# A graph network on one core: order of the work in the mixture loop, share of row sums outside it, tile padding, and load order in the attention stage

## The diff under test

- The stage before the mixture takes 250 tiles. The hooks are 25 at the start of the mixture (30 before), 120 in super blocks 0 to 4 and 80 in super block 5 (30 before), there over the experts only.
- Every block's tiles are padded to an even number, with tiles whose masks are empty: 1660 tiles instead of 1620. Both tiles of a pair then belong to one block, TensorE sums them in one group of six matmuls, and VectorE adds once for a pair.
- The input layer of the next super block, its gate and its first layer follow all experts of this one, on every engine; only the projections come behind them. The weights in `WORK` that space the hooks change. ScalarE's order is changed in the same way (left out below), and the pieces of the folded weights come at earlier hooks.
- In the attention stage the seven loads of `x` (896 KB each) no longer stand ahead of all steps, but one after each of rounds 0 to 6.
- The pad entries of the pair list are rows spread over the nodes instead of row 0.

```diff
--- before.py
+++ after.py
@@ -52,10 +52,10 @@
 NEAR_MASKS = 10
 LEAD = 3
 BLOCKS_HELD = 10
-ALONE = 300
-FIRST_HOOKS = 30
+ALONE = 250
+FIRST_HOOKS = 25
 HOOKS = 120
-LAST_HOOKS = 30
+LAST_HOOKS = 80
 NOWHERE = 1 << 14
 ER = 125
 EC = E // ER
@@ -70,7 +70,7 @@
 SB = 7
 NSB = NB // SB
 INC = ALONE + 2 * (FIRST_HOOKS + (NSB - 2) * HOOKS + LAST_HOOKS)
-MOST = -(-SB * (-(-E // P) + NB - 1) // (NB - 1))
+MOST = -(-SB * (-(-E // P) + 2 * NB - 1) // (NB - 1))
 TOK = SB * P
 HALF = TOK // 2
 X1, F1 = 8, 512
...
@@ -715,6 +718,10 @@
                 dve.wait_ge(first_found, 1)
                 then(dve.tensor_scalar(first_last[:, :], first_ps[:, :], float(-(-E // P) - 1), None, ALU.min))
                 then(dve.scalar_tensor_tensor(met_cols[:, :], first_last[:, 1:2], 1.0, first_last[:, 0:1], ALU.add, ALU.subtract))
+                then(dve.tensor_copy(met_odd[:, :], met_cols[:, :]))
+                then(dve.tensor_scalar(met_odd[:, :], met_odd[:, :], 1, None, ALU.bitwise_and))
+                then(dve.tensor_copy(met_extra[:, :], met_odd[:, :]))
+                then(dve.tensor_tensor(met_cols[:, :], met_cols[:, :], met_extra[:, :], ALU.add))
                 then(dve.scalar_tensor_tensor(weight[:, :], met_cols[:, :], 64.0, tie[:, :], ALU.mult, ALU.add))
                 dve.tensor_scalar(weights[:, 0, :], keep.ident[0:NB, 0:NB], weight[:, 0:1], None, ALU.mult).then_inc(weights_ready, 1)
                 dve.tensor_scalar(weights[:, 1, :], keep.ident[0:NB, 0:NB], met_cols[:, 0:1], None, ALU.mult).then_inc(weights_ready, 1)
...
@@ -929,7 +936,7 @@
         return (self.turn + rest // RING) * 16 + 16
 
 
-WORK = {"layer": 14, "sum": 10, "turn": 12, "gin": 9, "bias_turn": 10, "bias": 7, "logits": 15, "project": 19}
+WORK = {"layer": 14, "sum": 10, "turn": 8, "gin": 5, "bias_turn": 10, "bias": 7, "logits": 15, "project": 12}
 
 
 class Plan:
@@ -963,11 +970,12 @@
 
 NO_PLAN = Plan([], 0)
 FIRST_PLAN = Plan(gin_spots() + gate_spots() + first_spots(), FIRST_HOOKS)
-PLAN = Plan(sum((expert_spots(u) for u in range(6)), []) + gin_spots() + expert_spots(6)
-            + [("bias_turn", ("bias_turn", n)) for n in range(2)] + [("bias", ("bias", b)) for b in range(7)]
-            + [("layer", ("second", 7, t)) for t in range(4)] + gate_spots() + [("sum", ("sum", 7, b)) for b in range(7)] + first_spots()
+EXPERTS = (sum((expert_spots(u) for u in range(7)), []) + [("bias_turn", ("bias_turn", n)) for n in range(2)]
+           + [("bias", ("bias", b)) for b in range(7)] + [("layer", ("second", 7, t)) for t in range(4)]
+           + [("sum", ("sum", 7, b)) for b in range(7)])
+PLAN = Plan(EXPERTS + gin_spots() + gate_spots() + first_spots()
             + [("turn", ("project_turn", j)) for j in range(4)] + [("project", ("project", b)) for b in range(7)], HOOKS)
-LAST_PLAN = Plan(sum((expert_spots(u) for u in range(6)), []), LAST_HOOKS)
+LAST_PLAN = Plan(EXPERTS, LAST_HOOKS)
 
 
 class Hooks:
@@ -1023,8 +1031,8 @@
 
             pe.wait_ge(near.added, k - 2)
         for n in range(PARTS):
-            last = pe.matmul(sums_ps[at // 2 % 2][:, d * D:(d + 1) * D], near.is_src[:, at % NEAR_MASKS, :],
-                             near.rows[:, at % RING, n * D:(n + 1) * D], start=(n == 0), stop=(n == PARTS - 1))
+            last = pe.matmul(sums_ps[at // 2 % 2][:, 0:D], near.is_src[:, at % NEAR_MASKS, :],
+                             near.rows[:, at % RING, n * D:(n + 1) * D], start=(d == 0 and n == 0), stop=(d == 1 and n == PARTS - 1))
         last.then_inc(near.summed, 1)
@@ -1063,16 +1071,13 @@
         dve, near = self.dve, self.near
         if 2 * h % BLOCKS_HELD == 0:
             self.load(unit, h)
-        for d in range(2):
-            k, at = unit.first(h) + d, unit.place(h, d)
-            if d == 0:
-
-                dve.wait_ge(near.summed, k + 2)
-            if not (isinstance(k, int) and k < 1):
-                dve.wait_ge(near.added, k)
-            here = self.keep.acc[:, bass.ds(self.blocks[2 * h % BLOCKS_HELD + d], 1), :]
-            dve.tensor_tensor(here, self.sums_ps[at // 2 % 2][:, d * D:(d + 1) * D].rearrange("p (b d) -> p b d", b=1), here,
-                              ALU.add).then_inc(near.added, 1)
+        k, at = unit.first(h), unit.place(h, 0)
+        dve.wait_ge(near.summed, k + 2)
+        if not (isinstance(k, int) and k < 1):
+            dve.wait_ge(near.added, k)
+        here = self.keep.acc[:, bass.ds(self.blocks[2 * h % BLOCKS_HELD], 1), :]
+        dve.tensor_tensor(here, self.sums_ps[at // 2 % 2][:, 0:D].rearrange("p (b d) -> p b d", b=1), here,
+                          ALU.add).then_inc(near.added, 2)
 
 
 def first_neighbours(nc, io, keep, near):
...
@@ -1333,11 +1338,10 @@
                             load_next_weights(i * X0 + j * 2 + e, j * 2 + e + 1, j * 2 + e + 2)
                             move_block(j * 2 + e)
                     move_block(SB - 1)
-                    if not last:
-                        load_h(i + 1)
                     load_next_weights(i * X0 + X0 - 2, X0 - 1, None if last else 0)
                     if not last:
                         load_next_weights(i * X0 + X0 - 1, 0, 1)
+                        load_h(i + 1)
                     store_x(i)
 
                 for b in range(SB):
...
@@ -1493,18 +1497,16 @@
                         layer(q, 1, hooks, u)
                         layer(q + 1, 0, hooks, u)
                         sums_of_expert(q, i * S, C_E + u * SB, hooks, u)
-                    if not last:
-                        gin(i + 1, T_H1, i * T, C_G1, i * S, i * 8 + 4, hooks)
                     q = i * X0 + X0 - 2
                     layer(q, 1, hooks, 6)
                     layer(q + 1, 0, hooks, 6)
-                    sums_of_expert(q, i * S, C_E6_LAST if last else C_E6, hooks, 6)
-                    last_biases(i, i * T, T_W_LAST if last else T_W, i * S, C_BO_LAST if last else C_BO, hooks)
+                    sums_of_expert(q, i * S, C_E6, hooks, 6)
+                    last_biases(i, i * T, T_W, i * S, C_BO, hooks)
                     layer(q + 1, 1, hooks, 7)
+                    sums_of_expert(q + 1, i * S, C_E7, hooks, 7)
                     if not last:
+                        gin(i + 1, T_H1, i * T, C_G1, i * S, i * 8 + 4, hooks)
                         gate_logits(i + 1, i * T, T_X1, T_R1, hooks)
-                    sums_of_expert(q + 1, i * S, C_E7_LAST if last else C_E7, hooks, 7)
-                    if not last:
                         first_layer(i + 1, hooks)
                     projections(i, i * T, T_Z_LAST if last else T_Z, i * S, C_P_LAST if last else C_P, i * 8 + (4 if last else 8), hooks)
...
@@ -1822,26 +1823,23 @@
                         q = i * X0 + u
                         split_h2(q, hooks, u)
                         first_and_sums(q, u, i * S, C_E + u * SB, hooks)
-                    if not last:
-                        gin(i + 1, i * S, C_G1, hooks)
                     q = i * X0 + X0 - 2
                     split_h2(q, hooks, 6)
-                    first_and_sums(q, 6, i * S, C_E6_LAST if last else C_E6, hooks, last_weights=last)
+                    first_and_sums(q, 6, i * S, C_E6, hooks, last_weights=last)
                     hooks.upto("bias_turn", 1)
-                    c = C_BO_LAST if last else C_BO
+                    c = C_BO
                     for b in range(SB):
                         add_sum(x_now[:, b, :], i * S, c + b, (b + SB) % 2)
                         hooks.upto("bias", b)
+                    split_h2(q + 1, hooks, 7, last_weights=last)
+                    add_expert(7, i * S, C_E7, hooks)
+                    norm_stats(1, x_now, i * S, C_E7)
                     if not last:
-                        normalize(0, x_next, i + 1, i * T, (T_W_LAST if last else T_W) + 1)
-                    split_h2(q + 1, hooks, 7, last_weights=last)
-                    if not last:
+                        gin(i + 1, i * S, C_G1, hooks)
+                        normalize(0, x_next, i + 1, i * T, T_H1 + 3)
                         split_input(i + 1, hooks)
                         hooks.upto("logits", 1)
-                    c = C_E7_LAST if last else C_E7
-                    add_expert(7, i * S, c, hooks)
-                    norm_stats(1, x_now, i * S, c)
-                    normalize(1, x_now, i, i * T, T_W_LAST + 1 if last else T_R1 + 1)
+                    normalize(1, x_now, i, i * T, T_W + 1 if last else T_R1 + 1)
                     if not last:
                         gate_shifted(i + 1, i * T, T_R1)
                         split_h1((i + 1) * X0, hooks, 7)
@@ -1982,11 +1980,9 @@
                 sp.dma_start(step_edge[:, :], keep.table_dram[0:1, :]).then_inc(tables_in, 16)
                 sp.dma_start(step_block[:, :], keep.table_dram[1:2, :]).then_inc(tables_in, 16)
                 regs = registers(sp, "att_first", ASLOTS)
-                for n in range(NSB):
-                    sp.dma_start(keep.x[:, n * SB:(n + 1) * SB, :],
```

(46 more changed lines are left out.)

## What the kernel has to compute

```python
# 1 neighbour sum and two dense layers
h = segment_sum(ln(x)[src_of_edge], dst_of_edge) + ln(x)
x = x + (h @ W1 + b1) @ W2 + b2
# 2 dense mixture of 8 experts, softmax gate per node
y = ln(x)
w = softmax(y @ Wr + br)
for e in range(8):
    h = relu(bn(y @ W1[e] + b1[e]))
    h = relu(bn(h @ W2[e] + b2[e]))
    x += w[:, e] * (h @ Wo[e] + bo[e])
# 3 attention over edges, 4 heads of 64
f = ln(x)
z = leaky_relu(a1[dst] + a2[src])
x = x + relu(segment_sum(softmax_by_dst(z) * (f @ W_fc)[src], dst) + f @ W_res)
# 4 experts: 2 of 8, the same two for all nodes, gelu, hidden 512, layer norm
x = x + ln(moe(ln(x)) + ln(x))
return x
```

## The kernel as it stood

| | |
|---|---|
| time, median of 3 runs | 5662.21 us (5655.88 to 5664.83) |
| time of the profiled execution | 5650.67 us |
| its span | 5648.9 us |
| PE / PE weight loads | 4028.8 us (71%) / 3270.2 us (58%) |
| VectorE (DVE) | 3753.3 us (66%) |
| ScalarE (ACT) | 2061.3 us (36%) |
| GpSimd (POOL) | 3373.3 us (60%) |
| mean granted TensorE clock | 0.78 of full speed |
| indirect gathers of the neighbour sum | 1620, 1604.2 us busy |
| indirect gathers of the attention | 1664, 1633.4 us busy |
| HBM traffic | 770 MB, 136 GB/s over the span |

### Profiler output for the unedited kernel

One profiled execution on the slowest core, in us unless ns is written; L12 is line 12 of the kernel. 1 busy time (PEld: TensorE's weight loads), 2 busy tenths in 40 slices (PEclk: granted clock), 3 DMA queues, 4 the chain that ended last, 5 costly groups with the idle time before them and its releaser, 6 DMA issues. The chain is left out here.

```text
span 5648.9 us, 100156 instructions
## 1 busy us (share of the span) xinstructions
PE 4028.8 (71%) x20273; PEld 3270.2 (58%) x20274; DVE 3753.3 (66%) x11373; ACT 2061.3 (36%) x5999; POOL 3373.3 (60%) x3366
## 2 busy tenths in 40 slices
PE   0114665888888888879886777777777777774598
PEld 0112223666666666767675666666666666663498
DVE  8995444777767677776445666666666666663576
ACT  2210000424333342435453444444444444442454
POOL 0213776777777777775005777777777777774300
PEclk9555556989989898999896777677767777775799
DMA  2103555666666666665116666666666666668100
GB/s 76 40 28 83 156 155 155 185 177 189 189 178 194 172 198 174 195 185 155 44 48 180 157 157 158 156 157 156 158 155 157 158 156 157 155 153 84 43 20 26
DMA packets 547568, 780.39 MB, mean 138 GB/s; under 512 B 198308, under 2 KB 414731, under 8 KB 547143
## 3 DMA queue, kind: packets, MB, share of 16 engines
q0 software_dynamic: 184064, 544.81, 36.5%
q1 hardware_dynamic: 363204, 232.08, 16.8%
HBM read 731.35 MB, written 38.76 MB: 136 GB/s over the span
## 5 line engine op out<-in xcount | busy, mean ns | idle before, releaser
L2012 POOL DMA_INDIRECT att_gathered<-rows_dram,att_cols x1664 | 1633.4, 982 | 583.8 <-issue 395.0
L1010 POOL DMA_INDIRECT near_rows<-xn_dram,first_nodes x1620 | 1604.2, 990 | 561.7 <-issue 373.7
L2121 PE MATMUL att_sums_ps<-att_gathered,att_is_dst 128*128 128x260 f32 x3328 | 1305.4, 531 | 349.6 <-ACT att_gathered L2093 334.7
L2121 PEld LDWEIGHTS att_sums_ps<-att_gathered,att_is_dst 128*128 128x128 f32 x3328 | 778.0, 258 | 486.3 <-DVE att_is_dst L2040 341.8
L2093 ACT ACTIVATE att_gathered<-att_gathered 128x64 f32<-128x64 f32 x3328 | 872.1, 332 | 0.0
L2110 PEld LDWEIGHTS att_node_ps<-keep_node,att_to_edge 128*128 128x128 f32 x3328 | 668.6, 251 | 337.9 <-issue 249.1
L1074 DVE TENSOR_TENSOR first_acc<-mix_near_ps,first_acc 128x256 f32 x1320 | 556.2, 421 | 379.2 <-PE mix_near_ps L1026 156.8
L1026 PE MATMUL mix_near_ps<-near_rows,near_is_src 128*128 128x256 bf16 x3960 | 600.3, 288 | 198.0 <-DVE first_acc L1074 123.3
L2110 PE MATMUL att_node_ps<-keep_node,att_to_edge 128*128 x3328 | 553.7, 276 | 216.1 <-DVE att_to_edge L2036 216.1
L2086 ACT ACTIVATE att_gathered<-att_scores 128x8 f32<-128x8 f32 x832 | 173.5, 209 | 1248.6 <-DVE att_scores L2057 1240.7
L1026 PEld LDWEIGHTS mix_near_ps<-near_rows,near_is_src 128*128 128x128 bf16 x3960 | 354.1, 102 | 382.5 <-issue 272.9
(11 more groups left out here) (321 smaller groups left out, 6994.4 us busy)
## 6 DMA issues: line engine op xcount, KB each, us to landing
att_rows<-dst_list SPq DMA_DIRECT2D x832, 128.0 KB
mix_weights<-in_L_ffn_W SPq DMA_DIRECT2D x112, 256.0 KB
att_gathered<-rows_dram,att_cols POOLq DMA_INDIRECT x1664, 3.1
near_rows<-xn_dram,first_nodes POOLq DMA_INDIRECT x1620
mix_weights<-in_L_ffn_Wo SPq DMA_DIRECT2D x56, 256.0 KB
att_cols<-pair_list SPq DMA_DIRECT2D x832, 2.0 KB
xn_dram<-prep_parts SPq DMA_DIRECT2D x7, 1344.0 KB
rows_dram<-mix_rows SPq DMA_DIRECT2D x49, 132.0 KB
```

The costliest lines, as they stand in the source:

```text
L1010: pool.indirect_dma_start(out=near.rows[:, t % RING, :], out_offset=None, in_=keep.xn_dram[:, :], in_offset=bass.IndirectOffsetOnAxis(ap=k ...
L2012: pool.indirect_dma_start(out=gathered[:, u, g, :], out_offset=None, in_=keep.rows_dram[:, :], in_offset=bass.IndirectOffsetOnAxis(ap=cols ...
L2121: last = pe.matmul(sums_ps[u % TILES][:, 0:ROW], is_dst[:, u % MASKS, g, :], gathered[:, u % ASLOTS, g, 0:ROW], start=(g == 0), stop=(g == ...
```

## A guess before measuring

GpSimd's gathers were taken to bound the neighbour sum, then TensorE once they are over. The terms -77 + 35 - 18 + 12 + 15 + 1 gave -32 us, so 5630 us, range 5590 to 5672.

## Measured

New time over old: 0.9839, so faster.

The kernel takes 5569.44 us (median of 4 runs, 5564.5 to 5583.5), against 5663.52 us for the kernel before on the same chip: 94 us less, ratio 0.9839 (95% interval 0.9816 to 0.9861). The profiled execution took 5564.5 us, its span is 5562.6 us; that of before was 5648.9 us, so the two traces have 86 us between them.

A forecast was written before the change was run, and what follows sets the result against it.

The forecast's parts named there:

- 1 us of preparation: Whole kernel: more preparation was to cost 1 us.
- The start of the attention: Attention: GpSimd waits 31.1 us for its first columns behind 6.4 MB of x; 18 us of that was taken as gain.
- The mixture, put at -14 us: Mixture: the forecast's terms -77, +35, +12, +15 and +1 us taken together.
- 77 for reaching super block 5 earlier: Mixture: starting 50 tiles earlier with 10 fewer tiles at its start, 60 x 1.28 = 77 us gained.
- 16 for stalls and preparation: Mixture: 3 us lost in each of super blocks 0 to 4, 15 in all, and 1 us for more preparation.
- 35 for the 100 tiles: Super block 5: 100 more tiles, 40 of them padded, at about 0.35 us of TensorE each, 35 us lost.
- 12 for its uncovered tail: End of super block 5: the input layer loses its cover where gathers no longer bind, about 12 us lost.
- The strongest way to the other side: Five loop super blocks: uncovered tail makes TensorE the limit, 320 us not 307, costing 65 not 15; 5680 us; slower had 0.18.
- The 307: Loop super blocks: 240 tiles at GpSimd's gather pace of 1.28 us a tile, about 307 us each.
- the 3 us of stall: Super blocks 0 to 4: what the ring and halved additions leave of the uncovered tail, 3 us each.
- a partial relief: Super blocks 0 to 4: halved additions, on which TensorE waited 123 us, partly win back the tail's remaining loss.

## Looking back

### Why the prediction was wrong: it gave the pad rows no price

The forecast was 32 us less, 5630 us, with a range of 5590 to 5672; the kernel takes 5569.44 us, 94 us less. The direction was right, and the size was wrong by a term that the sum did not have.

**The main cause: pad entries that all named row 0.** The attention gathers by a list that is padded to 52 rounds of 16 steps, and its last steps hold only pads. Before the change all pads named one row, so a gather read that row 128 times; it landed after 16.0 us instead of 2.8, and the DMA engines were full at 83 GB/s instead of 159. GpSimd, whose next columns come through the same engines, stood 41 us waiting for them, and the last 52 gathers took 112 us instead of 66. Spreading the pads over the nodes, and nothing else, took the kernel before from 5666.53 to 5613.05 us, 53 us less; putting them back into the changed kernel cost 60 us. The failed step of the prediction is that its sum has no term for this line of the diff: the attention is given 18 us at its start and nothing at its end, and 1 us of preparation is all that could stand for the pads. With 53 us for them the same sum gives 85 us less, where 94 were measured. The page before had the sign in its lines of 40 slices: the DMA engines at their busiest, at 84 GB/s, for one slice just before the attention ends.

**The start of the attention, put at 18 us.** This was about right: GpSimd waited 17.1 us for its first columns instead of 31.1, which is 14 us less, and 34.2 us with the loads of x back in front in the changed kernel, which then took 21 us more. In the traces the loads are worth 13 to 17 us of that; the rest is within the noise.

**The mixture, put at -14 us (77 for reaching super block 5 earlier, less 16 for stalls and preparation, less 35 for the 100 tiles that it then carries, less 12 for its uncovered tail).** The two traces show -35: -72 up to the projections of super block 4, and +37 from there, against -61 and +47. Both parts were a little better than forecast. The strongest way to the other side was TensorE setting the pace of the loop at 320 us, against 307 by the pace of the gathers. The 307 was never there: super blocks 1 to 4 took 313 to 318 us before and 311 to 317 after, 1262 and 1259 us together, so the 3 us of stall that the forecast gave to each did not show in the period. The new stalls did come, 30 us of waiting for the next blocks (with 300 tiles ahead of the mixture 1 us at each super block instead of 6) and 25 us for the layer norm in 1600 us, but TensorE's waits on VectorE's additions fell from 163 to 31 us at the same time. With two additions for a pair, and all else as after the change, the kernel took 60 us more and the super blocks 321 to 331 us. So the danger was real and the halving of the additions met it; the forecast counted that as a partial relief only.

**What each part is worth.** Spread pads 53 us; x loads 13 to 21; with 300 tiles ahead of the mixture instead of 250 the kernel took 29 us more; with the old order of the input layer as well it took 6.5 us less than that, which is within the noise, and the new order makes the 250 possible. One addition for two tiles, together with the 40 padded tiles that it needs, comes out near nothing as a pair: with both, but with 300 tiles and the old order, the mixture ended at 2960 us, against 2962 before. It won some 11 to 16 us in four super blocks of the loop, and super block 5, which takes the 40 tiles, took 16 us longer. Under the new order and with 250 tiles, taking back the halved additions alone cost 60 us. So the parts do not simply add, though with 21 us for the loads they come to 96 us and the whole change to 94.

### What to carry to other kernels

Read every line of a diff that changes addresses in a padded or constant list, and look in the trace at the stretch where only pads are worked on: full DMA engines at half the usual GB/s (here 1.01 at 83, against 0.65 at 159) are its sign. Pads of an indirect load should name different rows, even if the rows are never used. A reordering that costs a little can be worth having for what it permits, and halving a small operation on a second engine can be what keeps the first at its pace; to price such pairs, undo one at a time from the changed kernel. When a difference of medians is larger than a stretch of the two traces shows, split that stretch: here 9 us by which one execution was faster hid part of the price of its slow end.

### What the runs showed of the hardware

- Gathers that read one row of 1056 bytes 128 times are slow by themselves: 0.56 us for a packet of that queue against 0.18, 16.0 us to landing against 2.8, and the 16 engines show as full (1.01) at 83 GB/s. Which part of the memory path makes the repeated row slow is not shown by any run here.
- Slow gathers slow the other queue down. The Trainium skill, page "DMA: Bandwidth & Descriptors", section "Issuing engines are not separate DMA queues", says that DMAs initiated by ScalarE, SyncE or GpSimd run on the same 16 DMA engines and interleave. The trace agrees: in the slow end the shares of the two queues come to 1.02, and a packet of SyncE's queue, whose loads were the same, took 0.280 x 16 x 90 / 4794 = 0.08 us before against 0.219 x 16 x 50 / 4329 = 0.04 us after.
- Indirect gathers kept a pace of 39 to 41 in 50 us in three stages: alone, beside TensorE at 40 to 46 of 50 us in the mixture, and in the attention. Super block 5 held that pace with TensorE at 46 of 50 us, which I had taken for a limit of one or the other.
